# Both halves of the values' products in one visit per block, in a fused-attention kernel

### What does this kernel compute?

```python
for i in range(L):                       # L = 4
    q, k, v, c = (heads(x @ W[i] + b[i]) for W, b in ...)
    s1 = 1.0 - jnp.einsum('bhld,bhrd->bhlr', c, c) / denom + eye
    s2 = jnp.einsum('bhld,bhrd->bhlr', q, k) * scale
    p = BETA * softmax(s1) + (1.0 - BETA) * softmax(s2)
    ctx = jnp.einsum('bhlr,bhrd->bhld', p, v)
    ...
```

### What was edited?

In `attention_order`, block m's products for the first half were listed after unit j = 3 of the same block, and those for the second half after unit j = 1 of the next block. Now both are listed after unit j = 1 of the next block, first half then second; after a run's last block the two copies out of PSUM follow them. Nothing else is edited.

```diff
             if j % 2:
-                m, half = (n - 1, 1) if j == 1 else (n, 0)
-                if 0 <= m < len(blocks):
-                    yield ("av", m) + blocks[m] + (half,)
+                m = n - 1
+                if j == 1 and 0 <= m < len(blocks):
+                    for half in range(2):
+                        yield ("av", m) + blocks[m] + (half,)
                     if m % NT == NT - 1:
-                        yield ("evac", m // NT, half)
-                        norms.append((m // NT, half))
+                        for half in range(2):
+                            yield ("evac", m // NT, half)
+                            norms.append((m // NT, half))
             if j == 0 and norms and norms[0][1] == 1:
                 yield from norm()
```

### Where does the old version spend its time?

How to read it: one execution, slowest core, us unless ns; L and a number is a source line. 1 busy time by engine, 2 the same in 40 slices (tenths; PEclk the granted TensorE clock), 3 DMA queues, 4 the chain that set the end, 5 groups by cost and what they waited for, 6 DMA issues and landing times. The chain is left out here.

```text
span 6064.1 us, 86979 instructions
## 1 busy us (share of the span) xinstructions
PE 4773.6 (79%) x27802; PEld 2087.8 (34%) x27802; DVE 2827.8 (47%) x6582; ACT 2623.9 (43%) x3639; POOL 132.8 (2%) x140
## 2 busy tenths in 40 slices
PE   2878778598878788698878778788878787788585
PEld 1233242344233232444232332434232332334353
DVE  2645646443645546343636446443636455443212
ACT  1635546224636456323636455423546355423010
POOL 2000000000000000000000000000000000000311
PEclk9979888769879888869889898869888798869798
DMA  5020211221120202130220202040220202041342
GB/s 160 17 77 2 77 42 36 77 90 48 31 77 2 77 19 60 54 113 22 57 77 2 77 14 64 14 153 15 64 64 14 77 2 77 14 153 43 92 103 73
DMA packets 213785, 353.42 MB, mean 58 GB/s; under 512 B 31864, under 2 KB 182884, under 8 KB 211633
## 3 DMA queue, kind: packets, MB, share of 16 engines
q1 hardware_dynamic: 185376, 280.48, 15.3%
q10 hardware_dynamic: 21776, 57.81, 3.1%
q0 software_dynamic: 6144, 9.02, 0.7%
HBM read 201.42 MB, written 148.98 MB: 58 GB/s over the span
## 5 line engine op out<-in xcount | busy, mean ns | idle before, releaser
L578 ACT ACTIVATE E<-PS 128x768 f32<-128x768 f32 x2592 | 1962.9, 811 | 1537.1 <-PE PS L531 952.6
L755 DVE TENSOR_REDUCE MX<-PS 128x1 f32<-128x384 f32 x2304 | 1187.3, 554 | 619.2 <-PE PS L622 582.0
L560 PE MATMUL PS<-E,VP 128*32 128x384 f32 x10368 | 1231.2, 547 | 9.2 <-ACT E L578 8.7
L622 PE MATMUL PS<-AK,AQ 64*128 64x384 f16 x2880 | 923.5, 377 | 377.2 <-DVE MX L755 172.9
L622 PEld LDWEIGHTS PS<-AK,AQ 64*128 64x128 f16 x2880 | 265.4, 98 | 838.7 <-DVE MX L755 471.0
L531 PE MATMUL PS<-CR,CL 64*128 64x384 f16 x2304 | 454.7, 389 | 88.9 <-DMA CR<-scratch_PDI 42.7
L531 PE MATMUL PS<-AQ,AK 64*128 64x384 f16 x2880 | 486.4, 335 | 41.9 <-ACT E L578 30.5
L752 DVE TENSOR_REDUCE FKP<-PS 128x3 f32<-128x384 f32 x576 | 311.1, 556 | 372.5 <-PE PS L630 298.8
L424 PE MATMUL PS<-XT,Wqkcv 96*96 96x384 f32 x768 | 316.9, 572 | 132.9 <-ACT XT L406 101.0
L582 DVE COPY PARTS<-PS 128x384 f32<-128x384 f32 x216 | 120.1, 556 | 558.8 <-PE PS L560 558.8
L531 PEld LDWEIGHTS PS<-AQ,AK 64*128 64x128 f16 x2880 | 140.7, 93 | 606.9 <-ACT E L578 500.6
(11 more groups left out here) (223 smaller groups left out, 4257.2 us busy)
## 6 DMA issues: line engine op xcount, KB each, us to landing
scratch_PDI<-PARTS SPq DMA_DIRECT2D x208, 288.0 KB, 4.1
scratch_XD<-E SPq DMA_DIRECT2D x48, 638.0 KB, 4.6
DW<-scratch_XD SPq DMA_DIRECT2D x36, 576.0 KB, 5.7
AK<-scratch_PDI SPq DMA_DIRECT2D x80, 192.0 KB, 3.8
AQ<-scratch_PDI SPq DMA_DIRECT2D x80, 192.0 KB, 3.8
scratch_XD<-PARTS SPq DMA_DIRECT2D x24, 638.0 KB, 4.0
CL<-scratch_PDI SPq DMA_DIRECT2D x64, 192.0 KB, 3.4
CR<-scratch_PDI SPq DMA_DIRECT2D x64, 192.0 KB, 3.8
```

The costliest lines, as they stand in the source:

```text
L560: last = v.eng.matmul(PS[32 * j:32 * j + 32, 4 + half, 0:HALF], VP[:, kt, g * G + j, :], halves(exp_tile(4 * n + 2 * half + j // 2))[:, j ...
L578: v.inc(v.eng.activation(halves(exp_tile(unit)), src, ACT.Exp, bias=bias, scale=scale), "e_act")
L622: last = v.eng.matmul(out, AQ[rows(par), pair, qt * P:(qt + 1) * P], AK[rows(par), pair, half * HALF:(half + 1) * HALF], start=True, stop= ...
L755: v.inc(v.eng.tensor_reduce(MX[:, half, h * NT + qt:h * NT + qt + 1], src, AX.X, ALU.max), "m_free")
```

### How fast was the old version?

| | before |
|---|---|
| median of 3 | 6060.15 us |
| profiled execution | 6065.97 us |
| its span | 6064.1 us |
| granted TensorE clock, mean | 0.848 |
| PE (matmul) busy | 4773.6 us, 79% |
| DVE (VectorE) busy | 2827.8 us, 47% |
| ACT (ScalarE) busy | 2623.9 us, 43% |
| exponentials, L578 | 2592, busy 1962.9 us, idle before them 1537.1 us |
| reductions of maxima, L755 | 2304, busy 1187.3 us |
| values' products, L560 | 10368 matmuls, busy 1231.2 us |

### Did it help?

Change in run time: +3.0%.

The changed kernel takes 6244.94 us (median of 4 runs, 6230.54 to 6255.52) beside 6063.6 us for the kernel before: ratio 1.0299, 95% interval 1.0272 to 1.0326, some 181 us slower. Its profiled execution took 6230.54 us, span 6228.7 us, 165 us more than the span of before.

A forecast was written before the change was run, and what follows sets the result against it. No engine was taken as full; ScalarE idles behind double visits. Some 9 us a layer pass over 16 passes gave 145 us, 115 after half-clock attention, nothing for the tail: 6170 us, range 6070 to 6265, slower 0.80.

The forecast's parts named there:

- +0.3 us on every block with 5 to 6 maxima: Middle of a layer pass: a block goes from 3.8 to 4.1 us, for 17 blocks.
- its own two figures, 1.38 and 2.20 us: Blocks with 5 to 6 maxima, before the change: the times by which visits follow each other, giving 3.8 us a block.
- That order hardly matters at half clock: About a fifth of the attention, at granted clock 0.50 with TensorE 90% busy: no loss there, leaving 115 of 145 us.
- ScalarE runs dry behind a double visit: At each double visit: two exponentials (1.46 us) in hand against 2.3 us to pass, so 0.85 us of idling per block.
- +0.5: Blocks without maxima: 3.1 us becomes 3.8, less overlap, so +0.5 us for about 8 blocks of 36.
- No change with 6 to 7 maxima, by VectorE's reductions: Blocks with 6 to 7 maxima: VectorE's reductions set about 4.4 us either way, so 0.
- Nothing for the tail: The tail's four passes: no change, as TensorE was expected to be the limit there.

### Why was the prediction right in direction and short in size?

The forecast was 6170 us, range 6070 to 6265, slower with a chance of 0.80; 6244.94 us was measured, inside the range, with a loss of 181 us instead of 110. Two steps of its sum missed, in opposite directions, so that the range held partly by luck: without the 104 us that it did not foresee as a gain, the same losses would give some 6350 us. A block here is the work on 128 keys, a run six blocks, a layer pass 36; products are the matmuls with the values (L562 in the kernel after), and a visit is TensorE's stay with them.

**The main cause of the outcome was not in the sum.** The change empties a place at every change of run. After the double visit that ends a run, TensorE has scores, maxima and two normalisations' transposes, and, at the three changes of run in blocks 10 to 26, for 4.3 to 5.9 us no products at all (2.1 to 2.4 us before), because the first half of the new run's first block now waits for the next block. It waits for VectorE, in 10 or 11 of 16 passes the clock falls to half, and in one such place, read row by row, the next double visit, partly at half clock, took 2.15 us instead of 1.43. With the first block of each run alone put back to two visits the kernel took 6095.54 us, 149 us less than the changed kernel (ratio to the kernel before 1.0052 instead of 1.0299); by the traces 83 us of them lie in blocks 10 to 26, 29 in blocks 2 to 9 and 23 between the attentions, and all half clock in blocks 10 and later went too (133 us before that edit). With the last block of each run put back instead it took 6214.04 us and the drops stayed. In the changed kernel's trace, blocks 13, 19 and 25, each the second of a new run, took 5.68, 6.11 and 5.34 us where the clock stayed full (5.11, 5.52 and 4.52 before) and 7.15, 8.00 and 6.74 us where it fell, in 10, 11 and 11 of 16 passes. By these numbers the clock has 51 us of those three blocks' loss, (10 x 1.47 + 11 x 1.89 + 11 x 1.40) us, and waiting at full clock 32 us, 16 x (0.57 + 0.59 + 0.82). The forecast put +0.3 us on every block with 5 to 6 maxima; the average was +0.45, with the other blocks between -0.2 and +0.7 and those three at +1.5 to +1.9. For a plain block with five maxima +0.3 was right: 3.58 us became 3.88. (The 3.8 us that the forecast gave such a block before is too long; its own two figures, 1.38 and 2.20 us, make 3.58.)

**That order hardly matters at half clock: wrong.** Blocks 2 to 9, with 6 to 7 maxima and largely at half clock, were set at no change. They became 104 us faster in total, because the clock, which falls there in both kernels, mostly comes back after 7 us and not after 34. With the double visit in the first nine blocks of a pass alone the kernel took 5997.15 us, 61 us less than before, and blocks 2 to 9 took 777 us instead of 871. With both visits late but separate they took 868 us, so it is the double visit that brings the clock back. Why it does is not shown.

**ScalarE runs dry behind a double visit: right.** The sum had a visit of 1.4 to 1.5 us and 0.85 us of idling; 1.43 us and 0.80 us (without maxima) to 0.96 us (with them) were measured. Without maxima a block went from 3.07 to 3.72 us, where +0.5 had been set, for nine blocks and not eight: 90 us instead of 64. A timeline of the changed kernel without maxima shows the two engines waiting for each other in turn:

```profile
533.24 0.50 PE L533 MATMUL PS<-AQ,AK 64*128 64x384 f16 x4
533.70 2.92 ACT L580 ACTIVATE E<-PS 128x768 f32<-128x768 f32 x4 [0.80 <-PE PS L533]
534.57 0.34 PE L533 MATMUL PS<-AQ,AK 64*128 64x384 f16 x2 [0.82 <-ACT E L580]
535.26 0.34 PE L533 MATMUL PS<-AQ,AK 64*128 64x384 f16 x2 [0.36 <-ACT E L580]
535.53 1.50 PE L562 MATMUL PS<-E,VP 128*32 128x384 f32 x16
```

ScalarE loses 0.80 us at the visit, and TensorE then 0.82 + 0.36 us at the scores, since only two units can be ahead. With two visits per block, each half a block later than at first, blocks without maxima took 3.07 us again, so it is the length of the visit and not the delay of the products. Delay has a price elsewhere: that kernel took 6168.13 us, 110 us more than before, with 25 us of it in blocks 10 to 26, 19 in blocks 27 to 35 (both around the ends of runs) and 63 between the attentions. With the double visit in the last ten blocks of a pass alone the kernel took 6117.78 us, +60.

**No change with 6 to 7 maxima, by VectorE's reductions: right where the clock was equal.** Block 9 took 5.31 us before and 5.29 after; blocks with six maxima away from a change of run, 16 and 23, even went from 4.37 to 4.17 us. Most of the blocks for which this step was meant ran at half clock before, where the step above decided. That VectorE's reductions set the time was not put to a test of its own.

**Nothing for the tail** was about right: 668 became 687 us, while it lay between 652 and 657 us in three kernels that left it alone; so 19 to 35 us may be its price. The 24 us between the attentions are not explained; the clock stood at half there for 1019 us instead of 971, and with the double visit in the first nine blocks alone the same part also grew, by 19 us, with 998 us at half.

### What carries over to other kernels?

When two short visits of an engine are merged, compare the merged visit with what its consumers have in hand: here two exponentials of 0.73 us against 1.43 us of visit and about 0.8 us of lead-in and lead-out (0.80 us of idling + 1.46 - 1.43). Then walk through the places where the steady order breaks, the change of a run above all: a piece of work that moved may have been the only thing that filled a gap there, and one such piece in six was worth 149 us. Price a stretch at half clock as its own case, since a new order may change how long it lasts.

### What did the runs show of the hardware?

TensorE's clock stayed at 1.2 GHz (granted 0.50) for 31 to 41 us in 15 of 16 layer passes of the kernel before while its rows showed it 90% busy with alternating scores, maxima and 1.51 us visits, and in most passes went to 2.4 GHz (1.00) within 7 us once a visit of 2.79 us at half clock stood in the same place. With the visits late but separate it stayed at half in that part for 659 us over the 16 passes, against 633 us before and 340 us with double visits. It fell again at changes of run, for 3 to 7 us at a time, 3.1 to 4.9 us after the last products, with scores and transposes in between, though TensorE was still busy 3.75 of 5.0 us in the window 512 to 517; the windows of the kernel after on either side of the fall:

```profile
512.00:517.00 5.00, 3.75 (x33) 1.39 (x32) 4.28 (x11) 3.24 (x6) 0.00 (x0) 1.00 0.00 0
517.00:523.50 6.50, 5.22 (x34) 1.81 (x35) 4.12 (x10) 2.95 (x5) 0.00 (x0) 0.74 0.01 3
```

The Trainium skill, TensorE: Matmul & The Clock Gate, section What's actually happening, says that "the default state is throttled, and activity releases the throttle". The fall behind the empty place agrees. The 34 us at 0.50 with TensorE 90% busy in its rows do not fit that sentence taken alone, and here the measurement decides. What in the order of the work made the difference was not isolated beyond the double visit itself.
